# Expert model block: six shared groups behind the expert loop, low parts on VectorE, expert words read inside a tile

### What is the reference?

```python
def _moe_forward(x, router_w, w1, w2, shared_gate_up, shared_down, shared_gate_w):
    xf = x.reshape(-1, d)                      # 4096 rows of 256
    logits = xf @ router_w                     # 8 experts, the best 2 of each row
    probs = jax.nn.softmax(logits, axis=-1)
    topw, topi = jax.lax.top_k(probs, K)
    combine = jnp.zeros((n, E), dtype=probs.dtype).at[jnp.arange(n)[:, None], topi].add(topw)
    h = jax.nn.silu(jnp.einsum('nd,edf->nef', xf, w1))
    ye = jnp.einsum('nef,efd->ned', h, w2)
    routed = jnp.einsum('ne,ned->nd', combine, ye)
    gu = xf @ shared_gate_up
    gate, up = (gu[:, :F], gu[:, F:])
    shared = jax.nn.silu(gate) * up @ shared_down
    shared = jax.nn.sigmoid(xf @ shared_gate_w) * shared
    return (routed + shared).reshape(b, t, d)
...
h = gelu(token projection of x)                # 16 x 256 rows of 256
h = h + _L0_attn_ref(_layernorm(h, axis=-1), ...)   # 16 heads of 64
h = h + _L0_ffn_ref(_layernorm(h, axis=-1), ...)
```

### What does the change do?

Group 2 of the shared network moves from before the loop to behind it (two before, six behind). Behind the loop the low parts of the hidden values are made by VectorE and no longer by GpSimd; the additions of the two expert rows are split into single instructions placed between the products and the low parts. The expert rows of two groups (before: one) are added by accumulating DMAs of GpSimd. TensorE reads the word for the next six tiles between the products of the down projection of a tile, not between two tiles. Before the loop the high parts of expert weights are made in another order, and the rows of group 0 are computed in two halves around the first two transposes.

```diff
--- before.py
+++ after.py
@@ -375,7 +375,7 @@
                                           ALU.subtract, ALU.mult).then_inc(s_z, 1)
 
 
-SHARED_EARLY = 3
+SHARED_EARLY = 2
 
 
 def main_phase(nc, bo, router_w, gate_w, w1, w2, gate_up, down, out, resid, z, z_at, norm_sems, zT, zT_at, zT_sems, ident, half_neg,
@@ -570,7 +570,7 @@
 
         EXPERTS_FIRST = SHARED_EARLY
         Z3_AT = (0, 1, 2, 0, 1, 2, 3, 4)
-        ADDED_BY_DMA = 1
+        ADDED_BY_DMA = 2
 
 
         FREE_P = 6
@@ -592,7 +592,7 @@
         CHOICE_STEPS, PLACE_STEPS = 7, GT + 3
         FIRST_STEPS = 4 + 2 + 1 + 2 + 1 + 1 + 4
         TABLE_STEPS = FIRST_STEPS + 4 + 2 + 1 + 2 + 1 + 2 + 4
-        Z3_FROM, Z3_STEP = 8, 6
+        Z3_IN_LOOP, Z3_FROM, Z3_STEP = (3, 4, 6, 7), 8, 7
         PAD_FROM, PAD_STEP = 10, 4
         TABLE_FROM = 20
 
@@ -677,7 +677,7 @@
             sp.dma_start(raw_gu[:], gate_up.rearrange("(c p) f -> p c f", p=P)).then_inc(s_gu_in, 16)
             sp.dma_start(raw_sd[:], down.rearrange("(c p) d -> p c d", p=P)).then_inc(s_gu_in, 16)
             sp.wait_ge(s_zst, 32 * (GROUPS - 1))
-            for g in range(SHARED_EARLY):
+            for g in range(3):
                 load_z3(g, 0)
                 load_z3(g, 1)
             sp.wait_ge(s_wo, 2 * GROUPS)
@@ -700,15 +700,19 @@
                 load_x(n)
                 if n >= PAD_FROM and (n - PAD_FROM) % PAD_STEP == 0 and (n - PAD_FROM) // PAD_STEP < E:
                     fill_up(sp, (n - PAD_FROM) // PAD_STEP)
-                if n >= Z3_FROM and (n - Z3_FROM) % Z3_STEP == 0 and (n - Z3_FROM) // Z3_STEP < 2 * (GROUPS - SHARED_EARLY):
+                if n >= Z3_FROM and (n - Z3_FROM) % Z3_STEP == 0 and (n - Z3_FROM) // Z3_STEP < 2 * len(Z3_IN_LOOP):
                     k = (n - Z3_FROM) // Z3_STEP
-                    load_z3(SHARED_EARLY + k // 2, k % 2)
+                    load_z3(Z3_IN_LOOP[k // 2], k % 2)
 
             for k in range(SLOTS):
                 sp.wait_ge(s_yst[k], 16 * len(range(k, RUN, SLOTS)))
-            for g in range(ADDED_BY_DMA, GROUPS):
+            load_back(2)
+            load_back(3)
+            load_z3(5, 0)
+            load_z3(5, 1)
+            for g in range(4, GROUPS):
                 load_back(g)
-            for g in (*range(ADDED_BY_DMA, SHARED_EARLY + 1), *range(ADDED_BY_DMA), *range(SHARED_EARLY + 1, GROUPS)):
+            for g in (2, 0, 1, *range(3, GROUPS)):
                 store_group(g)
             sp.wait_ge(s_out, 48 * GROUPS)
 
@@ -952,9 +956,9 @@
                 hidden_part(g, c2, 0)
                 hidden_part(g, c2, 1)
 
-            def shared_rows(g):
+            def shared_rows(g, halves=(0, 1)):
                 pe.wait_ge(s_hlo, FC * g + FC)
-                for j in range(2):
+                for j in halves:
                     if g == 0:
                         pe.wait_ge(*((s_zl2, DC * GROUPS), (s_lr, GROUPS))[j])
                     elif g == SHARED_EARLY:
@@ -994,27 +998,29 @@
             router_logits(GROUPS - 1, True)
             hidden_part(1, 0, 1)
             hidden_part(1, 1, 0)
+            hidden_part(1, 1, 1)
             router_ranks(GROUPS - 1, True)
-            hidden_part(1, 1, 1)
-            shared_rows(0)
-            for g in range(2, SHARED_EARLY):
-                hidden(g, 0)
-                hidden(g, 1)
-                if g + 1 < SHARED_EARLY:
-                    shared_rows(g - 1)
-
             def transpose_x(n):
                 pe.wait_ge(s_x_in[n % BUFS], 16 * (n // BUFS + 1))
                 for c in range(DC):
                     m = pe.transpose(xT_ps[n % 2][:, c * P:(c + 1) * P], xg[n % BUFS][:, c * P:(c + 1) * P], ident[:])
                 m.then_inc(s_xT, 1)
 
-            def experts_of(w):
-
-                word = pe.value_load(tile_expert[0:1, w:w + 1], min_val=0, max_val=E ** (HALF + 2) - 1)
-                e = {HALF * w + k: (word >> (BITS * (k + 1))) & (E - 1) for k in range(-1, HALF + 1)}
-                pe.wait_ge(s_w, e[HALF * w + HALF] + 1)
-                return e
+            def word_of(w):
+
+                if w == 0:
+                    pe.wait_ge(s_table, FIRST_STEPS)
+                elif w == FULL // HALF:
+                    pe.wait_ge(s_table, TABLE_STEPS)
+                return pe.value_load(tile_expert[0:1, w:w + 1], min_val=0, max_val=E ** (HALF + 2) - 1)
+
+            def last_of(word):
+                return pe.snap((word >> (BITS * (HALF + 1))) + 1)
+
+            def experts_of(w, word, last):
+
+                pe.wait_ge(s_w, last)
+                return {HALF * w + k: (word >> (BITS * (k + 1))) & (E - 1) for k in range(-1, HALF + 1)}
 
             def up(n, e):
                 pe.wait_ge(s_xl, n + 1)
@@ -1030,39 +1036,46 @@
                     m = pe.transpose(hT_ps[n % 2][:, c * P:(c + 1) * P], hg[n % 2][:, c * P:(c + 1) * P], ident[:])
                 m.then_inc(s_hT, 1)
 
-            def down_rows(n, e):
+            def down_rows(n, e, w=None):
+                word = last = None
                 pe.wait_ge(s_hl, n + 1)
                 for c in range(FC):
                     cols = slice(c * P, (c + 1) * P)
-                    m = three(pe, y_ps[n % 2][:, 0:D], hgT_hi[n % 2][:, cols], hgT_lo[n % 2][:, cols],
-                              dn_hi[:, c, bass.ds(e, 1), :], dn_lo[:, c, bass.ds(e, 1), :], c == 0, c == FC - 1)
+                    rows_hi, rows_lo = hgT_hi[n % 2][:, cols], hgT_lo[n % 2][:, cols]
+                    dn = [d[:, c, bass.ds(e, 1), :] for d in (dn_hi, dn_lo)]
+                    pe.matmul(y_ps[n % 2][:, 0:D], rows_lo, dn[0], start=c == 0, stop=False, skip_group_check=True)
+                    if w is not None and c == 0:
+                        word = word_of(w)
+                    elif w is not None:
+                        last = last_of(word)
+                    pe.matmul(y_ps[n % 2][:, 0:D], rows_hi, dn[1], start=False, stop=False, skip_group_check=True)
+                    m = pe.matmul(y_ps[n % 2][:, 0:D], rows_hi, dn[0], start=False, stop=c == FC - 1, skip_group_check=True)
                 m.then_inc(s_y, 1)
-
+                return word, last
+
+            shared_rows(0, (0,))
             pe.wait_ge(s_rank_read, GROUPS)
             transpose_x(0)
             transpose_x(1)
-            shared_rows(SHARED_EARLY - 2)
-            pe.wait_ge(s_table, FIRST_STEPS)
+            shared_rows(0, (1,))
+            word = word_of(0)
             pe.wait_ge(s_prod, FC * SHARED_EARLY)
-            e = experts_of(0)
+            e = experts_of(0, word, last_of(word))
             up(0, e[0])
             shared_rows(SHARED_EARLY - 1)
             for n in range(RUN):
-                if n and n % HALF == 0 and n != FULL:
-                    e = experts_of(n // HALF)
                 transpose_h(n)
                 if n + 2 < RUN:
                     transpose_x(n + 2)
-                ahead = e
-                if n + 1 == FULL:
-                    pe.wait_ge(s_table, TABLE_STEPS)
-                    ahead = experts_of(FULL // HALF)
+                ahead = experts_of((n + 1) // HALF, word, last) if (n + 1) % HALF == 0 else e
                 if n + 1 < RUN:
                     up(n + 1, ahead[n + 1])
                 if n == 1:
                     pe.wait_ge(s_added, 2 * SHARED_EARLY)
                 if n > 0:
-                    down_rows(n - 1, e[n - 1])
+                    found = down_rows(n - 1, e[n - 1], (n + 2) // HALF if (n + 2) % HALF == 0 and n + 2 < RUN else None)
+                    if (n + 2) % HALF == 0:
+                        word, last = found
                 e = ahead
 
 
@@ -1225,22 +1238,15 @@
             z2_hi(GROUPS - 1, 1)
             hidden_split_hi(0, 1)
             split_hi(0)
+            split_hi(1)
             act.activation(preload[:, 2:3], ident[:, 0:1], ACT.Exp)
             router_exps(GROUPS - 1)
             act.activation(preload[:, 3:4], ident[:, 0:1], ACT.Silu)
             silu(1, 0)
             hidden_split_hi(1, 0)
             silu(1, 1)
-            split_hi(1)
+            split_hi(2)
             hidden_split_hi(1, 1)
-            split_hi(2)
-            split_hi(3)
-            silu(2, 0)
-            split_hi(4)
-            hidden_split_hi(2, 0)
-            silu(2, 1)
-            split_hi(5)
-            hidden_split_hi(2, 1)
 
             def x_hi(n):
                 act.wait_ge(s_xT, n + 1)
@@ -1262,8 +1268,8 @@
 
             x_hi(0)
             x_hi(1)
-            split_hi(6)
-            split_hi(7)
+            for e in range(3, E):
+                split_hi(e)
             gated(0)
             for n in range(RUN):
                 hidden_hi(n)
@@ -1683,9 +1689,6 @@
             dve.wait_ge(s_hlo, FC)
             hidden_split_lo(1, 0)
             hidden_split_lo(1, 1)
-            add_shared(0)
-            product(2, 0)
-            product(2, 1)
 
             def x_lo(n):
                 dve.wait_ge(s_xh, n + 1)
@@ -1706,11 +1709,9 @@
```

(60 more changed lines are left out.)

### What does the profiler show before the change?

One profiled execution on the slowest core, in us unless ns is written; L12 is line 12 of the kernel. 1 busy time (PEld: TensorE's weight loads), 2 busy tenths in 40 slices (PEclk: granted clock), 3 DMA queues, 4 the chain that ended last, 5 costly groups with the idle time before them and its releaser, 6 DMA issues.

```text
span 1036.1 us, 23061 instructions
## 1 busy us (share of the span) xinstructions
PE 999.3 (96%) x7978; PEld 864.8 (83%) x7978; DVE 742.5 (72%) x1916; ACT 652.4 (63%) x1923; POOL 518.9 (50%) x561
## 2 busy tenths in 40 slices
PE   7989999999999999999999999999999999999996
PEld 5867888888888888888898889888887789999975
DVE  3767775787678578857858885786787766766676
ACT  4658874787578477848746884786676455555421
POOL 0025542557355556645555573656346495444533
PEclk9999999999999999999999999999999999999999
DMA  7210000101100010101011000101105726655486
GB/s 253 94 47 2 1 2 1 42 2 42 42 1 21 23 41 2 43 1 42 5 39 42 1 32 12 42 1 43 42 2 189 244 81 210 190 181 177 137 317 180
DMA packets 42536, 74.30 MB, mean 72 GB/s; under 512 B 8136, under 2 KB 27368, under 8 KB 42424
## 3 DMA queue, kind: packets, MB, share of 16 engines
q1 hardware_dynamic: 35384, 53.94, 15.9%
q0 software_dynamic: 6768, 18.88, 5.2%
q10 hardware_dynamic: 272, 0.00, 0.0%
HBM read 40.28 MB, written 32.52 MB: 70 GB/s over the span
## 4 chain that ended last, share of the span: by engine, by line
PE 76%; DVE 8%; ACT 4%; DMA 3%; issue 2%; SPq 1%; POOL 0%; POOLq 0%; DVEq 0%; ACTq 0%
PE proj_ps L73 12%; PE proj_ps L75 12%; PE proj_ps L74 12%; PE proj_ps L793 10%; PE pT_ps L780 10%; PE s_ps L762 9%; PE s_ps L73 2%; ACT prob L1090 2%; PE s_ps L75 2%; PE s_ps L74 2%; PE pT_ps L1030 1%; PE s_ps L1009 1%; DVE z L1425 1%; DMA back<-expert_out_rows 1%; DMA xg<-expert_in_rows 1%
## 5 line engine op out<-in xcount | busy, mean ns | idle before, releaser
L1090 ACT ACTIVATE prob<-s_ps,nmax 128x255 f32<-128x255 f32 x512 | 238.3, 480 | 140.1 <-DVE nmax L1298 139.1
L1795 POOL TENSOR_SCALAR prob<-prob,rinv 128x255 f32<-128x255 f32 x128 | 138.5, 1082 | 255.8 <-DVE rinv L1316 255.3
L1298 DVE TENSOR_REDUCE nmax<-s_ps 128x2 f32<-128x510 f32 x256 | 159.3, 679 | 23.3 <-PE s_ps L762 22.7
L780 PEld LDWEIGHTS pT_ps<-ident,prob 128*128 128x128 f32 x1024 | 114.6, 140 | 36.6 <-issue 28.4
L780 PE MATMUL pT_ps<-ident,prob 128*128 128x128 f32 x1024 | 136.7, 276 | 3.4 <-ACT probT L1116 3.1
L793 PE MATMUL proj_ps<-probT,v 128*64 128x256 f32 x1024 | 124.9, 386 | 0.0
L1797 POOL TENSOR_SCALAR prob<-prob,rinv 128x255 f32<-128x255 f32 x128 | 119.4, 933 | 0.0
L1305 DVE TENSOR_TENSOR qk_space<-proj_ps,qk_space 128x512 fp32r<-128x512 f32 x128 | 87.7, 685 | 34.9 <-ACT qk_space L1102 34.5
L1097 ACT ACTIVATE prob<-prob,rinv 128x255 f32<-128x255 f32 x128 | 67.1, 525 | 66.8 <-DVE rinv L1316 66.7
L762 PE MATMUL s_ps<-qk_space 64*128 64x256 f32 x1536 | 108.3, 287 | 0.4 <-DVE qk_space L1305 0.3
L1090 ACT ACTIVATION_READ_ACCUMULATOR prob<-s_ps,nmax 128x1 f32 x512 | 108.4, 212 | 0.0
(11 more groups left out here) (270 smaller groups left out, 2675.6 us busy)
## 6 DMA issues: line engine op xcount, KB each, us to landing
xg<-expert_in_rows SPq DMA_DIRECT2D x71, 130.0 KB
back<-expert_out_rows SPq DMA_DIRECT2D x7, 1024.0 KB, 14.9
xin<-in_x_dram SPq DMA_DIRECT2D x8, 512.0 KB, 4.1
z_columns<-z2T_hi SPq DMA_DIRECT2D x8, 512.0 KB, 2.6
z_columns<-z2T_lo SPq DMA_DIRECT2D x8, 512.0 KB, 3.6
z3T_hi<-z_columns SPq DMA_DIRECT2D x8, 512.0 KB, 4.2
z3T_lo<-z_columns SPq DMA_DIRECT2D x8, 512.0 KB, 5.7
out_dram<-resid SPq DMA_DIRECT2D x8, 448.0 KB
```

Of the source, the lines that this page charges most:

```text
L780: m = pe.transpose(pT_ps[h][:, o:o + P], prob[u_par(u)][:, h, qt, kt * P:(kt + 1) * P], ident[:])
L1090: m = act.activation(prob[u_par(u)][:, h, qt, 1:N], s_ps[b][h][:, qt * N + 1:(qt + 1) * N], ACT.Exp, bias=nmax[b][:, n:n + 1], accum_out=r ...
L1298: dve.tensor_reduce(nmax[b][:, 2 * h:2 * h + 2], s_ps[b][h][:].rearrange("p (q k) -> p q k", q=2)[:, :, 1:N], AX_X, ALU.max, negate=True). ...
L1795: pool.tensor_scalar(prob[k][:, 0, 1, 1:N], prob[k][:, 0, 1, 1:N], rinv[k][:, 1:2], None, ALU.mult).then_inc(s_nA1, 1)
```

### How fast was the old version?

| | before |
|---|---|
| time, median of 3 runs | 1038.2 us (1036.04 to 1041.13) |
| profiled execution, its time / its span | 1037.85 / 1036.1 us |
| TensorE busy | 999.3 us (96%) |
| VectorE, ScalarE, GpSimd busy | 742.5, 652.4, 518.9 us |
| last attention output products begin | 801 us |
| expert loop on TensorE | 842.6 to 981.6 us |
| tail, to TensorE's last product | 981.6 to 1031.4 us |
| TensorE busy, 1000 to 1020 us | 17.4 of 20 us |
| VectorE busy, 1000 to 1020 us | 19.2 of 20 us |

### What was expected?

TensorE was taken to bound the kernel from 803 us, but for gaps. Loop start 6.6 us earlier, loop about 2 us shorter, TensorE's end near 1026 instead of 1031.4, stores 4.9 us: about 5 us less; predicted 1033.0 us, range 1028.5 to 1037.5.

### Did it help?

New time over old: 0.9957, so close to no change.

The changed kernel takes 1034.2 us (median of 14 runs, 1031.33 to 1037.17) against 1037.76 us for the kernel before (14 runs in the same comparison): a ratio of 0.9957, 95% interval 0.9942 to 0.9971. By the ratio that is about 4.5 us less, between 3.0 and 6.0 us by the interval; the two medians lie 3.6 us apart.

The account below looks back on a forecast made before the run.

Parts of the forecast that it names:

- That the number of products stays the same: On TensorE from 803 us on: the product count is unchanged, so only gaps can be won or lost.
- The start of the loop: Ahead of the expert loop: it starts at 836 instead of 842.6 us, 6.6 us earlier, about 2 us of cover lost.
- The named waits: At the loop's start: first up product waits for tile 0's low part, first silu for five weight splits on ScalarE.
- The words: In the expert loop: words cost 0.2 to 0.4 us gaps before transposes; reading them under products saves about 2 us.
- The low parts on VectorE: Behind the loop: additions take 1.22 not 2.20 us; VectorE's 6.7 us per group stays under TensorE's 8.4; only the last group waits.
- The tail's length and the last group: Behind the loop: TensorE ends 52 to 53 us later, near 1026 us; last group waits some 2 us more than before.
- The way to the other side: Behind the loop: VectorE blocks on a late expert row, last chain grows 5 us more, 1044 us; slower had chance 0.09.

### Why was the prediction right, and which steps of it failed?

The forecast was 1033.0 us (1028.5 to 1037.5), faster; measured were 1034.2 us and a ratio of 0.9957, a gain of 0.43%, which is in the class "within 0.5%" (chance 0.42) and not in the likelier "faster by over 0.5%" (0.49). That the sum came near is in part luck. The forecast put the start of the expert loop 6.6 us earlier, the loop 2 us shorter and the part behind it 2 to 3 us longer. In the profiles TensorE was 9.5 us shorter ahead of the loop, the loop took the same time, and the part behind it was 3.6 us longer: three errors that cancel.

The stages, here as there, are of TensorE: "ahead" of the loop from the last attention output products to the first transpose of the loop, "behind" it from the first wide product of a shared group to the start of the last product. A shared group costs 8.3 us at full clock.

**The main cause** is that one shared group moved behind the expert loop, where its products stand in front of VectorE's additions; the rest of the change adds nothing that these runs can tell from noise. With this move and the order of work that goes with it ahead of the loop, but with low parts on GpSimd, whole additions and words between tiles, the kernel took 0.992 (0.9896 to 0.9945) of the time of before, and TensorE's stages were those of the whole change: 32.1 against 32.05 us ahead of the loop, 51.45 against 51.7 us behind it (before: 41.5 and 48.1 us). It held with only one group added by DMA as well: 0.9914, again 51.45 us. The move and the order of work ahead of the loop were not tried apart.

Behind the loop the six groups take 3.6 us more than five did, for 8.3 us of products, so 4.7 us of gaps are gone. Before, TensorE waited there three times for shared additions, 3.7 us in all, because VectorE first had to add the expert rows of the first group behind the loop, with those of the groups still owed. With the group moved, these additions are due one group later and all three waits are gone. The rest is the wait for the last group: 2.1 us before, 1.7 us in the changed kernel. Of the 5.8 us that the changed part got shorter in the profiles, these 4.7 us are the larger share.

**That the number of products stays the same** was right: 7978 in both. That only gaps could be won was not the whole of it, because the granted clock changed too.

**The start of the loop.** I gave 6.6 us for a group of 8.4 us, with 2 us of cover lost; TensorE was 9.5 us shorter there. The named waits came: 1.9 us for the low part of the first tile (0.5 us before) and a new one of 0.8 us for its hidden values. What I had not counted is that two old waits went, of 1.2 us for shared additions and 0.5 us for routing, and the clock. In the kernel before, TensorE's granted clock was low twice on the way into the loop, 0.57 from 818 us and 0.66 from 838 us; in the changed kernel once, 0.57 from 820 us. The stretches of before, then those of the changed kernel (start and end, length, busy time of PE, PEld, DVE, ACT and POOL, granted clock, DMA share, GB/s):

```profile
818.00:822.00 4.00, 3.75 (x10) 2.37 (x9) 3.34 (x19) 2.30 (x5) 1.33 (x2) 0.57 1.03 391
822.00:838.00 16.00, 14.21 (x90) 12.54 (x90) 12.83 (x34) 11.85 (x24) 11.13 (x11) 1.00 0.59 194
838.00:843.00 5.00, 4.88 (x29) 4.91 (x29) 1.87 (x5) 0.01 (x1) 5.00 (x5) 0.66 0.07 27
```

```profile
820.00:824.00 4.00, 4.00 (x12) 3.13 (x11) 3.36 (x19) 3.22 (x7) 4.00 (x4) 0.57 1.03 381
824.00:1028.00 204.00, 195.23 (x1481) 184.65 (x1480) 142.35 (x393) 96.50 (x253) 94.69 (x96) 1.00 0.62 195
```

In such a stretch narrow products start 0.21 us apart instead of 0.12, which is the level of 1.2 GHz instead of 2.4; each cost about 1.7 us. Without them the part ahead of the loop takes 38.1 and 30.35 us, 7.8 us less for the group of 8.3 us: 0.5 us of cover lost, not 2.

**The words.** I gave 2 us for reading the expert words under products. The runs show nothing of it: the loop took 140.5 us in both kernels, and with the words put back between tiles 139.8 us. The waits for a tile's rows grew in the loop (0.8 us before, 2.1 us changed, 1.8 us with the words put back), but without them the loops took 139.65, 138.4 and 138.0 us, so what the loop gained came with either place of the words. With the words between tiles a word costs a gap of 0.13 us, inside a tile one of 0.20 us. I had read 0.2 to 0.4 us of waiting from a few transposes, and taken for granted that products in the queue would cover the read.

**The low parts on VectorE.** I had the tail free of waits because additions would take 1.22 us and not 2.20 us. The durations were right, the step from them was not: with whole additions and low parts left on GpSimd and the group moved, six of twelve additions took 2.2 us and the tail was 0.2 us shorter still. With six groups VectorE has room for either. With five, the 1.22 us count: with the low parts and the split additions alone, and three groups ahead of the loop, the tail was 48.3 us, of which about 2.7 us were lost to the clock, so about 45.6 us at full clock against 48.1 us.

The Trainium skill, "SBUF — State Buffer", section "Who interferes with whom", states that a VectorE instruction with two SBUF inputs and a GpSimd instruction that reads SBUF contend for a shared read interface, and that this contention is an exclusive lock. The traces agree: an addition that began 0.4 us into a low part of 1.53 us took 2.20 us, one alone 1.22 us.

**The tail's length and the last group.** Forecast were 52 to 53 us to TensorE's end, counted from 981.6 us in the kernel before, 1.4 us ahead of the first wide product. From the same point 53.3 us were measured (974.6 to 1027.9 us), against 49.7 us before. The last wait was put at 2 us more than before; it is 1.7 us against 2.1 us. Both additions of group 7 do stand in the way, but the wait of 2.1 us for GpSimd's low part went at the same time.

**The way to the other side**, VectorE blocked on a late expert row, did happen: it waited 2.6 us for the row of group 4. TensorE had products of the next group to run and lost nothing there.

**What stays open.** On one chip the move alone gave 8 us (1041.71 to 1033.63), more than the 5.8 us of the profiled pair. From each run's mean granted clock, (1 - clock) times the span comes to 8.7 us on average in 13 runs of the kernel before there, to 4.4 us in 4 runs of the move alone, 3.1 us in 4 runs of the whole change with words between tiles, and 7.0 us in 4 runs of the whole change with its low parts on GpSimd. So up to half of what the move alone gave there, and more of what the whole change with words between tiles gave, is less time at the low clock. For the whole change as timed in the first comparison the same sum is 3.7 us (14 runs). That such stretches become fewer when TensorE waits less is likely and was not isolated: none of these kernels changes the clock alone. Nor is it shown whether the low parts on VectorE earn something by way of it.

### What carries over to other kernels?

When several engines finish a stage together, ask which piece of the slow engine's work is due first, and put independent work of the fast one in front of that date; here this was worth more than making the slow engine's instructions shorter. Try the parts of a change one by one: here one of three carried all that could be measured. And before a stage is compared between two traces, take out what the granted clock cost in each while the engine had work, or a saving of 2.5 us can look like none.

### What was not expected of the hardware?

- Stretches of low granted clock came out alike. In eight traces each single one behind the first 20 us and ahead of the last product came to 1.7 us of (1 - granted clock), summed in slices of 1 us, whether ahead of the loop, at 62 us, or in the tail; one of 8 us in one trace came to 3.4 us, of which 0.5 us fell in a wait. Some followed waits of TensorE: one of 3.1 us in the kernel with low parts and additions alone, of 2.1 and 2.2 us in the two kernels with a stretch at 1025 us, and of 0.5 and 1.2 us close together ahead of the one at 838 us in the kernel before. But the wait of 2.1 us at the end of the kernel before was followed by none before its last product, nor were those of 1.5 to 1.9 us in the kernels with the group moved.
- A read of a word from SBUF by TensorE's sequencer was not covered by the product ahead of it: 0.20 us were lost in the middle of a tile, 0.13 us between tiles.
- Additions of 128x1024 that were split and placed between other work mostly missed GpSimd's low parts: two of twelve took 2.2 to 2.3 us, against six of twelve where both additions of a group stood together.
- The start of the kernel alone shifted the rest by 2.4 us between two executions of the same code: 1.1 us of it were there by the second group's products (18.40 against 19.55 us), where the first product had started 0.3 us later, and a low clock from 62 to 67 us, which cost 1.7 us, was in the trace after and not in that before.
